# The gates silu(z) of a gated state-space block: all elements in one Silu pass inside element 0's scan, instead of exp, ln, exp and a product per element

**Trace summary.** The page is one execution under the profiler, slowest core; times in us unless marked ns, Lnnn a source line. Parts: engine busy times, 40 slices in busy tenths (PEclk is TensorE's granted clock), DMA queues, the critical chain, the costliest instruction groups (busy, mean ns, idle before and its releaser), DMA issues.

```text
span 225.7 us, 2790 instructions
## 1 busy us (share of the span) xinstructions
PE 178.3 (79%) x880; PEld 98.1 (43%) x880; DVE 178.5 (79%) x290; ACT 130.6 (58%) x288; POOL 122.4 (54%) x95
## 2 busy tenths in 40 slices
PE   2964996279545889897599887399995999889993
PEld 1232573024110133444356444055652666567772
DVE  0597777988999999859997994989986799686334
ACT  2439668369814458764648766437578464234452
POOL 0223544376943965984399599966996657010000
PEclk9967699559955556959979999679998899999999
DMA  6800156713321030130100304100000000000000
GB/s 212 283 0 0 47 142 184 282 49 92 79 62 46 0 93 3 36 103 0 49 3 8 86 0 113 53 23 0 0 3 25 0 1 17 9 4 20 26 23 23
DMA packets 17214, 12.42 MB, mean 55 GB/s; under 512 B 1736, under 2 KB 16560, under 8 KB 17072
## 3 DMA queue, kind: packets, MB, share of 16 engines
q1 hardware_dynamic: 15872, 11.14, 16.4%
q10 hardware_dynamic: 1328, 1.10, 1.6%
HBM read 8.03 MB, written 4.19 MB: 54 GB/s over the span
## 4 chain that ended last, share of the span: by engine, by line
PE 42%; DVE 26%; issue 13%; ACT 8%; POOL 7%; DMA 1%; POOLq 1%; SPq 0%; DVEq 0%; ACTq 0%
PE work L1050 15%; DVE state L799 10%; PE work L949 6%; DVE du_ps L790 5%; PE y_ps L1009 4%; POOL state L536 4%; PE du_ps L965 3%; PE delta_ps L965 3%; PE work L1048 2%; ACT da L578 2%; PE delta_ps L941 2%; PE work L1036 2%; PE du_ps L968 2%; DVE conv L748 1%; DVE sp_rest L767 1%
## 5 line engine op out<-in xcount | busy, mean ns | idle before, releaser
L536 POOL TENSOR_TENSOR state<-state,c_rep 128x1024 f32<-128x1024 f32 x31 | 73.0, 2357 | 44.8 <-DVE state L799 44.7
L799 DVE TENSOR_TENSOR_SCAN state<-da,du_ps 128x512 f32<-128x512 f32 x64 | 77.3, 1208 | 0.0
L578 ACT ACTIVATE da<-delta_ps,a_neg 128x256 f32<-128x256 f32 x128 | 53.2, 471 | 33.0 <-PE delta_ps L965 30.5
L1050 PE MATMUL work<-ew,xnt 128*128 128x256 f32 x256 | 65.9, 387 | 0.0
L790 DVE TENSOR_TENSOR du_ps<-du_ps,b_rep 128x512 f32<-128x512 f32 x64 | 43.7, 683 | 15.5 <-PE du_ps L965 11.0
L681 ACT ACTIVATE relus<-work,mask 128x256 f32<-128x256 f32 x64 | 30.1, 473 | 38.7 <-PE work L1050 37.4
L1050 PEld LDWEIGHTS work<-ew,xnt 128*128 128x128 f32 x256 | 45.2, 197 | 8.7 <-issue 0.3
L965 PE MATMUL du_ps<-stack,spread 96*128 96x512 bf16 x60 | 27.2, 454 | 24.6 <-DVE state L799 20.3
L965 PE MATMUL delta_ps<-stack,spread 96*128 96x512 bf16 x60 | 27.4, 457 | 0.0
L1009 PE MATMUL y_ps<-state,gather 128*32 128x256 f32 x256 | 24.2, 459 | 0.8 <-DVE state L929 0.8
L965 PEld LDWEIGHTS du_ps<-stack,spread 96*128 96x128 bf16 x60 | 6.4, 107 | 41.7 <-DVE state L799 22.0
(11 more groups left out here) (98 smaller groups left out, 208.9 us busy)
## 6 DMA issues: line engine op xcount, KB each, us to landing
turn<-parts SPq DMA_DIRECT2D x9, 256.0 KB, 2.6
stack<-turn SPq DMA_DIRECT2D x18, 128.0 KB, 2.9
ew<-ew_in SPq DMA_DIRECT2D x1, 2048.0 KB, 8.8
xs<-x_in ACTq DMA_DIRECT2D x1, 1024.0 KB, 8.2
out<-x SPq DMA_DIRECT2D x8, 128.0 KB, 1.7
turn<-parts SPq DMA_DIRECT2D x6, 128.0 KB, 1.9
stack<-turn SPq DMA_DIRECT2D x12, 64.0 KB, 2.0
ctx<-ctxt SPq DMA_DIRECT2D x2, 256.0 KB, 4.6
```

The lines of the kernel that those rows point to most:

```text
L536: nc.gpsimd.tensor_tensor(strips, strips, c_wide, ALU.mult).then_inc(scaled, 1)
L578: ins = nc.scalar.activation(da[:, m % DA_RING, cols], delta_ps[:, m % 2, cols], ACT.Exp, scale=a_neg[:, at:at + 1])
L799: nc.vector.tensor_tensor_scan(state[:, m // NU % RING, cols], da[:, m % DA_RING, :], du_ps[:, m % DU_RING, :], 0.0, ALU.mult, ALU.add).th ...
L1050: ins = nc.tensor.matmul(ps, xnt[:, b, t, k, :], ew[:, k, cols], start=False, stop=(k == 1))
```

**Old kernel.**

| | before |
|---|---|
| median of 3 runs | 226.66 us (223.62 to 227.76) |
| profiled execution | 227.52 us, span 225.7 us |
| PE busy | 178.3 us (79%) |
| DVE busy | 178.5 us (79%) |
| ACT busy | 130.6 us (58%) |
| POOL busy | 122.4 us (54%) |
| mean granted TensorE clock | 0.847 |
| chain that ended last | PE 42%, DVE 26%, issue 13%, ACT 8%, POOL 7% |

**Computes.**

```python
x = x + tanh(g_xattn[0]) * ssm(ctx_1024, z=layernorm(x))
x = x + tanh(g_ffn[0]) * moe(layernorm(x))

def ssm(hidden_states, z, ...):
    x = einsum('ed,bld->bel', in_proj_w, hidden_states)
    u = silu(causal_depthwise_conv(x, conv_w) + conv_b)        # 4 taps
    x_dbl = einsum('ke,bel->bkl', x_proj_w, u)                 # dt_lo 8, B 16, C 16
    delta = softplus(dt_proj_w @ dt_lo + dt_proj_b)
    A = -exp(A_log)
    # over l = 0..255, state (b, 256, 16)
    state = state * exp(delta * A) + (delta * u) * B
    y = sum_n(state * C) + D * u
    y = y * silu(z)                    # the gate that the change is about
    return swapaxes(y, 1, 2)

def moe(x, ...):                       # 8 experts of 256x256, two chosen
    top_idx = top_k(x @ gate_w + gate_b, 2)
    all_out = relu(einsum('nsd,edo->nseo', x, expert_w) + expert_b)
    return mean of the two chosen experts
```

**Change tried.** ScalarE makes the gates of all four elements at bank 10 of element 0: it loads the table set that has Silu, applies Silu with the layer norm's scale and bias straight to `xs`, one instruction of 256 columns for each element and half, and loads the set with exp and ln again. `gate_z` holds all elements, and `z_norm`, the product on VectorE and the semaphores between the passes go.

```diff
--- before.py
+++ after.py
@@ -79,7 +79,7 @@
 PREPARE_1 = (("c_rep", 0), ("dt0", 0), ("dt1", 0), ("soft", 0), ("delta", 4), ("high", 5), ("rest", 5), ("mid", 7),
              ("low", 8))
 
-Z_AT = (("z_exp", 6), ("z", 12))
+Z_BANK = 10
 
 FINISH = (("gate", 4), ("yt", 5), ("residual", 6), ("normalize", 8), ("xt", 9), ("logits", 10), ("choose", 11))
 FINISH_2 = (("gate", 3), ("yt", 4), ("residual", 5), ("normalize", 6), ("xt", 7), ("logits", 9), ("choose", 10))
@@ -132,9 +132,7 @@
     banks = NU * SB
     last = NB * banks
     at = [[] for _ in range(last + 1)]
-    for b in range(NB):
-        for name, bank in Z_AT:
-            at[banks * b + bank].append((name, b))
+    at[Z_BANK].append(("z_gates", None))
     for b in range(1, NB):
         for name, bank in PREPARE_1 if b == 1 else PREPARE:
             at[(0 if b == 1 else banks * b) + bank].append((name, b))
@@ -211,8 +209,7 @@
         a_neg = sb("a_neg", [P, H * NK * NJ])
         tanh_g = sb("tanh_g", [P, 2])
         half_tanh = sb("half_tanh", [P, 1])
-        gate_z = sb("gate_z", [P, 2, H, L])
-        z_norm = sb("z_norm", [P, H, L])
+        gate_z = sb("gate_z", [P, NB, H, L])
         stats = sb("stats", [P, NB * H, 6])
         moments = sb("moments", [P, NB * H, 2])
         var_eps = sb("var_eps", [P, NB * H])
@@ -278,8 +275,7 @@
         stored = sem("stored")
         ones_made, eb_split, eb_cleared = sem("ones_made"), sem("eb_split"), sem("eb_cleared")
         z_vars, z_rstd, z_bias = sem("z_vars"), sem("z_rstd"), sem("z_bias")
-        z_normed, z_exped, z_lned = sem("z_normed"), sem("z_exped"), sem("z_lned")
-        z_sigmoid, z_gated = sem("z_sigmoid"), sem("z_gated")
+        z_gated = sem("z_gated")
         tanh_done, a_exped, a_made = sem("tanh_done"), sem("a_exped"), sem("a_made")
         in_ready, tap_done, conv_done = sem("in_ready"), sem("tap_done"), sem("conv_done")
         u_done = sem("u_done")
@@ -583,26 +579,15 @@
                 act.wait_ge(conv_done, H * (b // PAIR + 1))
                 nc.scalar.activation(u[:, b], conv[:, :, b * L:(b + 1) * L], ACT.Silu).then_inc(u_done, 1)
 
-            def exp_z(b):
+            def gates_of_z():
+
+                nc.scalar.preload_act_table_set("silu_and_others")
                 act.wait_ge(z_bias, 1)
-                if b:
-
-                    act.wait_ge(z_gated, b)
-                if b >= 2:
-
-                    act.wait_ge(yz_done, b - 1)
-                for h in range(H):
-                    t = b * H + h
-                    ins = nc.scalar.activation(z_norm[:, h, :], xs[:, b, h, :], ACT.Identity, scale=rstd[:, t:t + 1],
-                                               bias=neg_mean_rstd[:, t:t + 1])
-                ins.then_inc(z_normed, 1)
-                act.wait_ge(z_normed, b + 1)
-                nc.scalar.activation(gate_z[:, b % 2], z_norm[:], ACT.Exp, scale=-1.0).then_inc(z_exped, 1)
-
-                act.wait_ge(z_exped, b + 1)
-                nc.scalar.activation(gate_z[:, b % 2], gate_z[:, b % 2], ACT.Ln, bias=1.0).then_inc(z_lned, 1)
-                act.wait_ge(z_lned, b + 1)
-                nc.scalar.activation(gate_z[:, b % 2], gate_z[:, b % 2], ACT.Exp, scale=-1.0).then_inc(z_sigmoid, 1)
+                for t in range(NB * H):
+                    ins = nc.scalar.activation(gate_z[:, t // H, t % H, :], xs[:, t // H, t % H, :], ACT.Silu,
+                                               scale=rstd[:, t:t + 1], bias=neg_mean_rstd[:, t:t + 1])
+                ins.then_inc(z_gated, 1)
+                nc.scalar.preload_act_table_set("natural_log_exp_and_others")
 
             def copy_dt_lo(b):
                 ps = await_slot(act, "dt_lo", b)
@@ -681,7 +666,7 @@
                 nc.scalar.activation(relus[:, tile % 2, e * DI:(e + 1) * DI], ps, ACT.Relu,
                                      scale=mask[:, b, unit // NE, e:e + 1]).then_inc(free_of("expert", b, unit), 1)
 
-            run = {"z_exp": exp_z, "dt_lo": copy_dt_lo,
+            run = {"z_gates": lambda _: gates_of_z(), "dt_lo": copy_dt_lo,
                    "b_rep": lambda b: copy_rep("b_rep", b_rep, b), "c_rep": lambda b: copy_rep("c_rep", c_rep, b),
                    "dt0": lambda b: soften(0, b), "dt1": lambda b: soften(1, b), "soft": soft, "high": high,
                    "mid": mid, "normalize": normalize, "xt": copy_xnt, "expert": expert}
@@ -755,11 +740,6 @@
                         else:
                             ins.then_inc(conv_done, 1)
 
-            def gate_of_z(b):
-
-                dve.wait_ge(z_sigmoid, b + 1)
-                nc.vector.tensor_tensor(gate_z[:, b % 2], z_norm[:], gate_z[:, b % 2], ALU.mult).then_inc(z_gated, 1)
-
             def delta(b):
 
                 for n, hs in enumerate(halves_of(b)):
@@ -803,8 +783,8 @@
             def gate(b):
 
                 dve.wait_ge(summed, (b + 1) * SB)
-                dve.wait_ge(z_gated, b + 1)
-                nc.vector.tensor_tensor(yz[:], y_ps[:], gate_z[:, b % 2], ALU.mult).then_inc(yz_done, 1)
+                dve.wait_ge(z_gated, 1)
+                nc.vector.tensor_tensor(yz[:], y_ps[:], gate_z[:, b], ALU.mult).then_inc(yz_done, 1)
 
             def residual(b):
                 for t in range(NT):
@@ -891,7 +871,7 @@
                 await_read(dve, "expert", b, t * NE + NE - 1)
                 onto_x1(NE - 1).then_inc(res_done, 1)
 
-            run = {"z": gate_of_z, "delta": delta, "gate": gate, "residual": residual,
+            run = {"delta": delta, "gate": gate, "residual": residual,
                    "normalize": normalize_last, "choose": choose, "fold_late": fold_late, "finish": finish, "combine": combine}
             convolve(0)
             convolve(1)
```

**Predicted.** The scan was taken to pace the kernel, VectorE being busier but stopped by long ScalarE visits elsewhere. Terms +2.8 (element 0), -3.3 (products) and -1.0 (ScalarE relief) gave -1.5 us: 225.3 us, range 221.8 to 229.2.

**Effect.** Slower: a run takes 1.1% more time than it did.

| | before | changed |
|---|---|---|
| median of 22 runs each | 226.75 us (223.48 to 228.31) | 228.12 us (226.22 to 229.66) |
| ratio of undisturbed runs | 1 | 1.0112, 95% interval 1.0074 to 1.015 |
| profiled execution | 227.52 us, span 225.7 us | 226.47 us, span 224.7 us |
| DVE busy | 178.5 us | 173.4 us |
| ACT busy | 130.6 us | 126.2 us |

What follows compares the result with a forecast made beforehand.

Steps and rivals of the forecast that it cites:

- The delay of the scan: Element 0: a ScalarE visit of 7.0 to 7.4 us starts the scan of bank 13 2.8 us later, its product gone.
- The products of elements 1 to 3: VectorE, nearly full in elements 1 to 3, loses products of 3.57 us: about 3.3 us won.
- Relief of ScalarE: Elements 1 to 3: ScalarE relieved of 3 us three times, shortening the multiply's 11.0 us wait for TensorE; 1 us won, estimated.
- strongest rival: The seven-microsecond stall keeps TensorE's clock low longer; little later gain, first loss 5 us, time 229 us; no separate chance given.

Runs made afterwards that it cites:

- visits of 4.0, 6.6 and 10.7 us: Changed kernel with Identity for Silu and no table loads in the visit, 224.42 us; unedited again, 228.26 us; with its eight Silus done twice, 230.69 us.

**Why the prediction was wrong.**

The forecast was 225.3 us, 1.4 us below the 226.7 us of before; the kernel takes 228.1 us, inside the stated range of 221.8 to 229.2 but on the other side.

**Main cause.** The visit to the Silu tables at bank 10 of element 0 (table load, eight Silus, table load) costs more than the work that it replaces. The larger part is one late scan. ScalarE issues exponentials only two banks ahead, and the visit holds it for 6.6 us, so the scan of bank 13 waits 5.0 us for its exponentials. With nothing moved but the visit, three banks later behind the exponentials of bank 15, that wait was gone and the kernel took 223.3 us instead of 228.1. With the visit left out (and the gates set to one) it took 220.8 us. So by the medians the visit at bank 10 costs 7.35 us, and the product and the chain of passes that it replaces were worth 5.2 us (220.8 against 225.9 for the kernel before on the same chip).

**The delay of the scan: right.** Forecast: a visit of 7.0 to 7.4 us, and the scan of bank 13 2.8 us later than before although its product is gone. Measured: 6.77 instead of 3.99 us from the scan of bank 12 to that of bank 13, 2.8 us later. The visit itself was shorter, 6.6 us: the eight Silus, priced at 0.55 to 0.6 us each, last 0.59 us each but overlap a little, and take 4.04 us together. Counted from the scan of bank 12 it began at the late end of what was forecast, and the two made up for each other. The delta softening of 1.5 us still stood between the visit and the exponentials, as forecast.

The Trainium skill, in "ScalarE: Activation LUTs", section "What ACT_TABLE_LOAD costs", gives 1283 ns for a load and another 1380 ns of drain for each switch of set. The trace has the first (1.28 us) and not the second: the first load starts 0.02 us after the exponentials end and the Silus start as it ends, and at the other end of the visit the gaps are as small. Here the measurement decides; with the drains of that page the visit would have been an estimated 2.8 us longer.

**The products of elements 1 to 3: right, a little low.** Forecast: 3.3 us won there. Counted from the scan of bank 13 to the end, the kernel before takes 162.9 us and the one that lacks only the products 159.3, a gain of 3.6. In all, the products were worth 5.65 us by the medians and 5.9 in the traces, as much as they last. That each of them was fully on the path is shown for the first alone (3.99 us from scan to scan with it, 1.71 without, for a product of 2.35).

Their length varied (0.67 to 2.35 us) with what GpSimd did. Three of the four met a GpSimd instruction of 512 or 1,024 columns that had started before them, and ended 0.55 us after it. For one, the product of 59.92 us ended at 62.27 and the GpSimd multiply of 59.38 at 61.72. That is the rule of the Trainium skill, "SBUF — State Buffer", section "SBUF: two separate sides": a VectorE instruction with two SBUF inputs and a GpSimd instruction that reads SBUF exclude each other, and the one that starts first has the port for its whole length. The trace agrees.

**Relief of ScalarE: not settled.** Forecast: 1 us from the chain of four kinds of pass (scaled copy, exp, ln, exp) gone from elements 1 to 3. The kernel that lacks chain and product is 1.1 us shorter from the scan of bank 12 to the end than the kernel that lacks the product alone, but its median is 0.5 us longer (220.8 against 220.3, six runs each).

**The step that failed: the visit was priced at its delay of the scan alone.** The forecast added +2.8 for the scan, -3.3 for the products and -1.0 for ScalarE, and put what happens behind the stall at nothing. In the traces the same terms are +2.8, -3.6 and -1.1, and a fourth of +2.7 stands behind the scan, +0.8 us in all (+1.1 by a second trace of the changed kernel; the medians say +1.4). Put otherwise, the visit at bank 10 costs 7.8 us: 5.1 at the scan of bank 13, and 2.7 behind it. That second part is TensorE at 1.2 GHz in places where it otherwise has 2.4. One is around the scans of banks 47 and 48, where the multiply of bank 48 waits 2.12 us for TensorE and without the visit does not wait. The other is at the first experts of the last element, where four matmuls take 1.91 instead of 1.03 us and the stretch from the last scan to the end takes 36.7 us instead of 35.0. By the traces the changed kernel is 1.5 us ahead up to bank 47, loses 2.2 us from there to bank 48, 0.3 soon after and 1.7 in the tail.

The prediction named a loss by the clock only as its strongest rival, as a low clock right after the stall that eats the gain and makes the first loss 5 us. That its time of 229 us lies near the measured 228.1 is partly luck: the clock is right, the place is not. Between 60 and 100 us the mean granted clock was 0.60 before and 0.63 after, so mostly at the lower level in both, and the scans of banks 13 to 23 keep their distances.

**What stays open.** Why the clock's low stretches lie where they do. The second loss does not follow the length of the delay: with visits of 4.0, 6.6 and 10.7 us the scan was 2.2, 5.1 and 9.0 us late, and the loss behind it was 2.6, 2.7 and 2.6 us (3.1 in the second trace of the 6.6 us visit). All four traces of kernels with a visit at bank 10 have it; none of the four other traces has the drop in the tail. The late scan of bank 48 goes with the moment at which the clock rises, in all eight traces, and the kernel that lacks only the products has it too (4.3 us from bank 47 to 48) without any such visit. So it belongs to where the work stands against the clock's changes and not to the visit as such; that is read from the traces, and no run moved the clock alone. Nor is it known why the first scan starts at 28.7 us in one execution and at 32.6 in another, before anything that the change touches. The medians of the kernel without visit and of the one with the visit at bank 13 (220.8 and 223.3 us) differ although their traces agree to 0.1 us from bank 12 on. In the profiled executions all of their difference, 3.5 us, is there ahead of the first scan; the other runs have no trace.

**What to carry to other kernels.**

Before a long visit is put into an engine that feeds a loop, count how much of the consumer's work is ready at that point, add what stands in the queue between the visit and the next item the consumer needs, and look for the place where that engine already waits for something else. Here three banks' distance decided between 228.1 and 223.3 us. The four products taken off VectorE, one of the two busiest engines, were worth about their full duration (5.65 us of 5.9). So the merged pass was a gain at bank 13 (223.3 against 225.9 us), and only its place made it a loss. A forecast of a delay needs a term for what the matmul clock does in the stretches that it shifts: here 2.6 to 3.1 us.

**What the runs showed of the hardware.**

- Two table loads and eight Silus run with gaps of at most 0.02 us: 1.28, 4.04 and 1.28 us in a visit of 6.6 us.
- A loss of 2.6 to 3.1 us behind a scan that is late by 2.2 us or by 9.0 us alike, with the granted clock still at its lower level at the scan of bank 47 (0.50 from 142 to 150 us) and once more in the tail (0.61 from 198 to 202 us).
- A VectorE product with both inputs in SBUF took 0.67 us where GpSimd ran nothing longer than 16 columns beside it, and 1.36 to 2.35 us when a GpSimd instruction of 512 or 1,024 columns had started before it. Each time it ended 0.55 us after that instruction.
